# Causal preparations: rests of q and k one batch later in the norm's pauses, output product ahead of q

## The edit

VectorE's `rest` of q and k for batch b - 1 moves into the norm of batch b + 1, one turn later. The subtraction for q stands between the centring and the sum of squares, that for k behind the variance, followed by the first product of q's rotation. The swap product and the sum of q stand in the second norm while ScalarE squares; the rotation of k stays where it was. VectorE's wait for its own last rest at the end of each turn is gone. ScalarE's second parts and GpSimd's rests follow one turn later. The stores' semaphore is split in three, one for each part. TensorE multiplies the output product of batch b + 2 ahead of q and turns it ahead of v; ScalarE evicts it between the two second parts.

```diff
-def layer_norm(dve, ..., act_steps=None, between=None):
+def layer_norm(dve, ..., act_steps=None, between=None, squared=None):
...
         src = cen
+    if squared:
+        squared()
     if act_steps:
         dve.wait_ge(act_steps.sem, act_steps.at(b, f"{tag}_sq"))
...
+def stores_of(k):
+    return sum(p == k for p in PARTS_Q + PARTS_K)
...
-                def project(b, more):
-                    if more:
-                        add(b + 1)
-                        norm_h(b + 1, lambda: turn(b, 0))
-                        norm_x(b + 1, lambda: turn(b, 1))
...
-                    for n, name in enumerate("qk"):
-                        dve.wait_ge(AC.sem, AC.at(b, f"{name}_p0"))
-                        dve.wait_ge(PR.sem, PR.at(b - 1, f"{name}_rest2"))
-                        dve.tensor_tensor(rest[n][:, :], stay[n][:, :], part[n][0][:, :], ALU.subtract)\
-                           .then_inc(*DV(f"{name}_rest"))
-                    dve.wait_ge(DV.sem, DV.at(b, "k_rest"))
+                def rest_of(b, n):
+                    name = "qk"[n]
+                    dve.wait_ge(AC.sem, AC.at(b, f"{name}_p0"))
+                    dve.wait_ge(PR.sem, PR.at(b - 1, f"{name}_rest2"))
+                    dve.tensor_tensor(rest[n][:, :], stay[n][:, :], part[n][0][:, :], ALU.subtract)\
+                       .then_inc(*DR(f"{name}_rest"))
+
+                def project(b, late):
+                    def first_squared():
+                        if late:
+                            rest_of(b - 1, 0)
+                    def first_between():
+                        if late:
+                            rest_of(b - 1, 1)
+                        turn(b, 0, 0)
+                    def second_squared():
+                        turn(b, 0, 1)
+                        turn(b, 0, 2)
+                    def second_between():
+                        for k in range(3):
+                            turn(b, 1, k)
+                    add(b + 1)
+                    norm_h(b + 1, first_squared, first_between)
+                    norm_x(b + 1, second_squared, second_between)
...
             def _(pool):
-                with nc.gpsimd.Fori(0, B - 1) as b:
-                    norms(b + 1)
-                    thirds(b)
+                with nc.gpsimd.Fori(1, B - 1) as b:
+                    root(b + 1, "h")
+                    thirds(b - 1)
+                    root(b + 1, "x")
...
             def _(pe):
                     mm.then_inc(*PE("xt"))
+                    if out_more:
+                        out(b + 2)
                     pe.wait_ge(AC.sem, AC.at(b, "xt"))
...
+                    if out_more:
+                        turn(b + 2)
                     pe.wait_ge(AC.sem, AC.at(b - 1, "v"))
...
                     mm.then_inc(*PE("v"))
-                    if out_more:
-                        out(b + 2)
-                        turn(b + 2)
...
             def _(act):
-                def batch(b, more, out_more):
+                def batch(b, late, more, out_more):
...
                     if more:
                         square_h(b + 1)
+                    if late:
+                        second_part(b - 1, 0)
+                    if out_more:
+                        out(b + 2)
+                    if late:
+                        second_part(b - 1, 1)
                     if more:
                         square_x(b + 1)
+                    first_part(b, 0)
+                    first_part(b, 1)
                     act.wait_ge(PE.sem, PE.at(b, "v"))
                     act.activation(v[:, bass.ds(b * NT, NT), :], v_ps[:, :, :], ACT.Copy).then_inc(*AC("v"))
-                    if out_more:
-                        out(b + 2)
...
```

More of the change, by code:

```diff
@@ L111, with layer_norm @@
                ("a_log", 1), ("g1", 1), ("g2", 1), ("b_ffn1", 4), ("b_ffn2", 1)])
-def layer_norm(dve, steps, pool_steps, b, tag, x, out, st, cen, sq, eps, centre=True, act_steps=None, between=None):
+def layer_norm(dve, steps, pool_steps, b, tag, x, out, st, cen, sq, eps, centre=True, act_steps=None, between=None, squared=None):
     src = x
@@ L185, in store @@
                     if parts[blk] == k:
-                        sp.dma_start(stack_of(scratch, b, blk), self.tiles[n][k][:, :]).then_inc(done, 16)
+                        sp.dma_start(stack_of(scratch, b, blk), self.tiles[n][k][:, :])\
+                          .then_inc(done[k], 16)
     def wait(self, sp):
@@ L238, in _ @@
                 with nc.sync.Fori(0, B - 1) as b:
-                    parts.store(sp, ready, (q_stack, k_stack), b, stored)
-                parts.store(sp, ready, (q_stack, k_stack), B - 1, parts.stored)
+                    parts.store(sp, ready, (q_stack, k_stack), b, [stored] * 3)
+                parts.store(sp, ready, (q_stack, k_stack), B - 1, [parts.stored] * 3)
                 sp.wait_ge(rest_in, 49)
@@ L1146, in causal_prepare @@
         swap_ps = [sc.ps(f"{n}_sw_ps", [P, S]) for n in "qk"]
-        stored = sc.sem("stored")
+        stored = [sc.sem(f"stored{k}") for k in range(3)]
         if way_out:
@@ L1155, in causal_prepare @@
         AN, PR = Steps(sc.sem("act_norm"), "h_sq x_sq"), Steps(sc.sem("pool_rest"), "q_rest2 k_rest2")
-        DV = Steps(sc.sem("dve"), "q_stay q_swap q_turned k_stay k_swap k_turned "
-                                  "q_rest k_rest")
+        DV = Steps(sc.sem("dve"), "q_stay q_swap q_turned k_stay k_swap k_turned")
+        DR = Steps(sc.sem("dve_rest"), "q_rest k_rest")
         PE = Steps(sc.sem("pe"), "xt q q_sw k k_sw v")
-        AC = Steps(sc.sem("act"), "xt v q_p0 k_p0 q_p1 k_p1")
+        AC, A1 = Steps(sc.sem("act"), "xt q_p0 k_p0 v"), Steps(sc.sem("act_p1"), "q_p1 k_p1")
         ident = PACK_F.of(wt, "ident")
@@ L1165, in _ @@
             def _(sp):
-                sp.sem_inc(stored, 1)
+                for k in range(3):
+                    sp.sem_inc(stored[k], 1)
                 def ready(k, name, b):
-                    steps, step = ((AC, "p0"), (AC, "p1"), (PR, "rest2"))[k]
+                    steps, step = ((AC, "p0"), (A1, "p1"), (PR, "rest2"))[k]
                     sp.wait_ge(steps.sem, steps.at(b, f"{name}_{step}"))
-                    sp.wait_ge(stored, 1)
+                    sp.wait_ge(stored[k], 1)
                 with nc.sync.Fori(0, B - 1) as b:
                     parts.store(sp, ready, (q_stack, k_stack), b, stored)
-                parts.store(sp, ready, (q_stack, k_stack), B - 1, parts.stored)
-                sp.wait_ge(stored, 16 * 2 * BLK * (B - 1) + 1)
+                parts.store(sp, ready, (q_stack, k_stack), B - 1, [parts.stored] * 3)
+                for k in range(3):
+                    sp.wait_ge(stored[k], 16 * stores_of(k) * (B - 1) + 1)
             @block.vector
@@ L1181, in _ @@
                 DV.lead(dve)
+                DR.lead(dve)
                 if way_out:
@@ L1192, in add, with norm_h @@
                         dve.tensor_tensor(xb, xb, n_ps[:, :, :], ALU.add).then_inc(*DW("add"))
-                def norm_h(b, between=None):
+                def norm_h(b, squared=None, between=None):
                     if way_out:
@@ L1198, in norm_h, with norm_x @@
                     layer_norm(dve, DN, PO, b, "h", x[:, bass.ds(b * NT, NT), :], h[:, bass.ds(b * NT, NT), :], st,
-                               cen[:, :, :], sq[:, :, :], EPS_LN, act_steps=AN, between=between)
-                def norm_x(b, between=None):
+                               cen[:, :, :], sq[:, :, :], EPS_LN, act_steps=AN, between=between, squared=squared)
+                def norm_x(b, squared=None, between=None):
                     dve.wait_ge(DN.sem, DN.at(b, "h_out"))
@@ L1205, in norm_x, with turn @@
                     layer_norm(dve, DN, PO, b, "x", h[:, bass.ds(b * NT, NT), :], xn[:, :, :], st2, None, sq[:, :, :],
-                               EPS_RMS, centre=False, act_steps=AN, between=between)
-                def turn(b, n):
+                               EPS_RMS, centre=False, act_steps=AN, between=between, squared=squared)
+                def turn(b, n, k):
                     name = "qk"[n]
[L1211 to L1219, removed]
@@ L1221, in project @@
-                def project(b, more):
-                    if more:
-                        add(b + 1)
-                        norm_h(b + 1, lambda: turn(b, 0))
-                        norm_x(b + 1, lambda: turn(b, 1))
-                    else:
-                        turn(b, 0)
-                        turn(b, 1)
-                    for n, name in enumerate("qk"):
-                        dve.wait_ge(AC.sem, AC.at(b, f"{name}_p0"))
-                        dve.wait_ge(PR.sem, PR.at(b - 1, f"{name}_rest2"))
-                        dve.tensor_tensor(rest[n][:, :], stay[n][:, :], part[n][0][:, :], ALU.subtract)\
-                           .then_inc(*DV(f"{name}_rest"))
-                    dve.wait_ge(DV.sem, DV.at(b, "k_rest"))
+                    if k == 0:
```

(65 more changed lines are left out.)

## What the kernel has to compute

```python
x = x + _L0_attn_a_ref(_layernorm(x), ...)   # its output product runs inside the layer 2 preparation
x = x + _L0_ffn_ref(_layernorm(x), ...)      # layer 2, and again as layer 4
...
def _mha(x, w_qkv, w_o):                     # x is _rmsnorm(_layernorm(x), g1)
    q, k, v = jnp.split(x @ w_qkv, 3, axis=-1)
    q, k, v = (to_heads(q), to_heads(k), to_heads(v))
    q = _rope(q, cos, sin)
    k = _rope(k, cos, sin)
    scores = jnp.einsum('bhqd,bhkd->bhqk', q, k) / jnp.sqrt(jnp.float32(HD))
```

## Where the time went without the edit

| what | us |
|---|---|
| median of three runs | 2891.19 (2886.99 to 2901.08) |
| the profiled execution | 2887.43 |
| its span | 2885.7 |
| VectorE busy in the span | 2045.7 (71%) |
| layer 2 preparation, first to last VectorE instruction | 746.61 to 867.98 |
| layer 4 preparation, the same | 2190.75 to 2299.07 |
| 780 to 800, in layer 2: PE, VectorE, ScalarE, GpSimd busy | 13.09, 16.43, 7.58, 6.38 of 20.00 |
| 2240 to 2260, in layer 4: the same | 13.43, 16.15, 7.17, 6.20 of 20.00 |
| skip addition x + h at 759.89, with no GpSimd rest in that turn yet | 0.68 |
| skip addition x + h at 788.23, GpSimd's rest of k starting at 788.92 | 1.28 |

### Its profile

How to read it: one execution, slowest core, us unless ns; L and a number is a source line. 1 busy time by engine, 2 the same in 40 slices (tenths; PEclk the granted TensorE clock), 3 DMA queues, 4 the chain that set the end, 5 groups by cost and what they waited for, 6 DMA issues and landing times. The chain is left out here.

```text
span 2885.7 us, 44190 instructions
## 1 busy us (share of the span) xinstructions
PE 1978.1 (69%) x10732; PEld 674.0 (23%) x10732; DVE 2045.7 (71%) x4222; ACT 1281.0 (44%) x1571; POOL 911.7 (32%) x1072
## 2 busy tenths in 40 slices
PE   4479999998667888861316766666676588887622
PEld 2112222211232222241201111111132222222321
DVE  6637777778576787757266888989935677776671
ACT  5778999995433454500014333333123335554000
POOL 2210000000132333310227888888811313332102
PEclk7789999999777999955657777777688789998555
DMA  4332111111142111120300000000001411110203
GB/s 150 90 92 62 57 53 56 56 38 32 48 113 56 46 47 42 36 91 0 106 0 0 1 0 0 0 0 0 0 0 44 130 40 46 46 47 30 87 0 106
DMA packets 131987, 133.56 MB, mean 46 GB/s; under 512 B 18240, under 2 KB 120768, under 8 KB 131648
## 3 DMA queue, kind: packets, MB, share of 16 engines
q1 hardware_dynamic: 130624, 129.95, 15.4%
q0 software_dynamic: 1280, 2.62, 0.3%
HBM read 68.80 MB, written 57.02 MB: 44 GB/s over the span
## 5 line engine op out<-in xcount | busy, mean ns | idle before, releaser
L606 ACT ACTIVATE h_pr<-h_s 128x1024 f32<-128x1024 f32 x512 | 498.0, 1022 | 97.5 <-PE h_s L645 86.2
L945 ACT ACTIVATE layer_attn_pr<-layer_attn_s 128x1024 f32<-128x1024 f32 (+2 forms) x384 | 327.7, 882 | 335.1 <-PE layer_attn_s L995 334.8
L699 DVE TENSOR_REDUCE h_top<-h_m 128x1 f32<-128x512 f32 x512 | 333.7, 681 | 104.7 <-PE h_m L622 103.8
L2317 POOL TENSOR_TENSOR all_v<-ss_st,ss_c_sb 128x512 f32<-128x512 f32 x256 | 328.7, 1296 | 75.3 <-DVE ss_st L2254 71.5
L930 POOL TENSOR_SCALAR_AFFINE_SELECT layer_attn_pr<-layer_attn_pr 128x256 f32<-128x256 f32 (+1 forms) x384 | 185.5, 483 | 497.2 <-ACT layer_attn_pr L945 497.0
L967 PE MATMUL layer_attn_m<-layer_attn_ks,layer_attn_qs 64*128 64x128 bf16 (+3 forms) x1024 | 278.4, 315 | 50.0 <-DVE layer_attn_top L1075 37.6
L1075 DVE CUSTOM_DVE_ANT_0 layer_attn_masked_m<-layer_attn_m,layer_attn_ramp 128x384 bf16<-128x384 f32 (+1 forms) x512 | 303.2, 614 | 13.2 <-PE layer_attn_m L967 6.1
L2254 DVE TENSOR_TENSOR_SCAN ss_st<-ss_decay,ss_u 128x512 f32<-128x512 f32 x256 | 310.0, 1211 | 0.0
L658 PE MATMUL h_o<-h_pr,h_vq 128*32 128x512 f32 x2048 | 274.5, 608 | 0.5 <-ACT h_pr L606 0.5
L645 PE MATMUL h_s<-h_qs,h_ks 64*128 64x512 bf16 x1024 | 222.9, 386 | 6.9 <-ACT h_pr L606 5.6
L1071 DVE TENSOR_REDUCE layer_attn_top<-layer_attn_m 128x2 f32<-128x256 f32 (+1 forms) x256 | 142.9, 560 | 104.0 <-PE layer_attn_m L971 98.9
(11 more groups left out here) (349 smaller groups left out, 3185.1 us busy)
## 6 DMA issues: line engine op xcount, KB each, us to landing
layer_attn_qs<-stack_q SPq DMA_DIRECT2D x128, 98.0 KB
h_ks<-stack_k SPq DMA_DIRECT2D x128, 96.0 KB
stack_q<-heads_layer_q_part SPq DMA_DIRECT2D x96, 128.0 KB, 2.3
stack_k<-heads_layer_k_part SPq DMA_DIRECT2D x96, 128.0 KB, 2.3
layer_attn_ks<-stack_k SPq DMA_DIRECT2D x128, 96.0 KB
expert_planes<-layer_experts_in_zeros SPq DMA_DIRECT2D x16, 512.0 KB, 2.9
h_qs<-stack_q SPq DMA_DIRECT2D x64, 98.0 KB
stack_q<-heads_h_q_part SPq DMA_DIRECT2D x48, 128.0 KB, 2.3
```

Source lines behind the costliest of these rows:

```text
L606: act.activation(pr[2 * (p % 2) + p2][:, :, :], s_ps[p2][:, :, :], ACT.Exp, scale=1.0)\
L699: dve.tensor_reduce(top[g % 2][:, j % 2, j // 2, qt:qt + 1], m_ps[(g + n) % 2][:, :], AX.X, ALU.max, negate=True).then_inc(m_read, 1)
L945: act.activation(pr_of(g, u)[:, :, 0:w], s_ps[u % 2][:, :, 0:w], ACT.Exp, scale=SCALE)\
L2317: pool.tensor_tensor(hc[j % HC], st[j % STATES][:, :], c_sb[f][:, :], ALU.mult)\
```

## Timing with the edit

New time over old: 0.9945, so faster.

The changed kernel takes 2879.26 us (median of five, 2872.82 to 2883.43) against 2891.19 us before: a ratio of 0.9945, interval 0.9925 to 0.9966, so 10 to 22 us faster. (The time of the kernel before is the median of five executions too.) The profiled execution took 2879.32 us. Its total for VectorE is nearly the old one, and GpSimd's grew from 911.7 to 922.0 us.

A forecast was written before the change was run, and what follows sets the result against it. VectorE was taken to set the turn in both preparations. Layer 2 gives 1.9 x 7 = 13 us, layer 4 1.6 x 7 = 11, stage ends 1 each: 26 from 2891, so 2865 us, range 2852 to 2880.

The forecast's parts named there:

- The collisions: Both preparations: GpSimd's second rests, moved beside the norm's output and q's sum, may hit two VectorE instructions: 0.2 to 0.3 us more a turn.
- The two pauses: Layer 2 turn, VectorE's two waits for ScalarE's squares: filling them with moved work credited with 0.6 and 0.8 us.
- The ends of the stages: End of each preparation, layers 2 and 4: the earlier turn of x gives 1 us each.
- The edge of the loop: VectorE's wait at the loop's edge for its own last rest goes, giving about 0.7 us a turn.
- TensorE comes late in layer 4: Layer 4: q and k products have less time before VectorE wants them, some 0.2 us a turn at the lower clock.

## Review

### Why the prediction came out as it did

**The sum.** 26 us was forecast, 12 measured, with an interval of 10 to 22. 2879 lies in the range of 2852 to 2880, 1 us from its upper end. The kernel is faster because VectorE sets the turn of both preparations and lost its pauses: with GpSimd's subtractions cut to a column in both kernels, so that nothing collides with them, the new order takes 12.29 us a turn in layer 2 where the old one takes 13.53. The direction and the places of the gain were right. The collisions were priced much too low, the two pauses were credited with 0.4 us a turn too much, and a loss outside the preparations was missing. That the time still lies in the range is in part luck: the ends of the stages gave 3.3 us more than forecast, and without them it would have been 2882 or 2883.

In what follows the rest of q or k is VectorE's subtraction of the first bf16 part, a second rest is GpSimd's subtraction of the second part, and the root is GpSimd's inverse root of a norm's variance, for which the norm's output waits.

**The edge of the loop (0.7 us a turn forecast): right in size.** VectorE's wait for its own last rest kept the next turn 1.35 us behind (1.24 in layer 4); now the next turn starts after 0.60. Alone, though, it is worth that only in layer 2. With the wait alone removed from the old kernel, layer 2's turn fell from 14.13 to 13.31 us and layer 4's rose from 12.64 to 12.82, because VectorE then ran into GpSimd's subtractions twice.

**The two pauses (0.6 and 0.8 forecast): 0.5 and 0.5.** The first goes from 1.46 us between the starts of the centring and the sum of squares to 1.54, with an instruction of 0.60 inside. In the second the swap product does not follow the norm's output closely (0.26 us idle, with or without a collision): norm's output to sum of squares took 1.48, and takes 2.30 in the changed kernel with GpSimd's second rests cut, with 1.33 us of work moved in. Over the fourteen turns these 0.4 us come to 5 or 6 us.

**The collisions (0.2 to 0.3 us a turn more, forecast): the step that failed.** The prediction said that the cost of meeting GpSimd's second rests "stays and may hit two instructions instead of one: 0.2 to 0.3 more a turn". It gave no price to the other direction, that a moved VectorE instruction holds up GpSimd's root. VectorE's skip addition and its norm's output, with two SBUF operands each, met a second rest and were done 0.55 us after its end (before, 788.96 to 789.51; changed, 793.60 to 794.15). The old place cost 0.6 us in layer 2, since the addition started 0.42 us into the second rest of q (787.81) and had only its remainder to sit out. The new place costs twice. The output of the norm starts 0.06 us after the second rest of q, and waits for nearly all of it: 0.95 us. And VectorE's rest of k, moved behind the variance, holds up GpSimd's root by 0.49 us (1.50 instead of 1.01), just when VectorE will need it. Between variance and norm's output 1.79 us pass, where the work there (2.04 before, less 1.33 moved out, plus 0.60 moved in) would take 1.31: another 0.48. Together 1.43 against 0.60 before, 0.8 more a turn and not 0.25.

With GpSimd's second rests cut to a column the turn of the changed kernel fell from 13.24 to 12.29 us in layer 2 and from 11.62 to 10.79 in layer 4; with q's product with the cosine ahead of the rest of k the root fell from 1.50 to 1.01 and the turn of layer 2 to 12.87.

In layer 2 the account of a turn closes: 0.75 at the edge + 0.52 + 0.51 in the pauses + 0.59 (the skip addition, free again) less 0.48, 0.94 and 0.1 of small gaps is 0.9, as measured. In layer 4 it closes too: 0.64 at the edge, 0.45 and 0.53 in the pauses and 0.89 from the centring, free again, less 0.86 at the norm's output, 0.56 ahead of it and 0.08 of small gaps is 1.0. There the second rests cost what they cost before, and the time lost ahead of the norm's output, where the root is held up, is what came on top: 0.5 more a turn. Over both layers the collisions cost some 6 us more than forecast (0.6 us a turn in layer 2, 0.3 in layer 4), the largest single part of the missing gain and the main cause that 12 us came instead of 26; the pauses come next.

How long VectorE waits is not the same beside each GpSimd instruction. The norm's output waited for the second rest of q to its end: 793.60 plus 0.55 is the end of the norm's output. Beside the root (128x4) VectorE did not wait: with q's product with the cosine first, the rest of k, started 0.56 us after the root, took 0.68 us while the root ran on.

**TensorE comes late in layer 4 (0.2 us a turn forecast): hardly.** Before, the granted clock was 0.79 from 2240 to 2260 in layer 4, against 0.82 from 780 to 800 in layer 2. Five of seven turns kept 11.6 to 11.7 us, the others 10.67 (the first, with nothing from a batch before) and 11.86. q's product starts 0.94 us after the transposes of x end, where it was 1.79 (x is evicted 0.13 us after them instead of 0.99), as ScalarE's second casts no longer stand in front. In the old kernel TensorE was itself close to setting layer 4's turn: with GpSimd's second rests cut there, 0.89 us of collision vanished, waits for TensorE such as 0.80 us for the swap product took its place, and the turn stayed at 12.38 to 12.64. So layer 4 gained 1.0 us a turn from the new order as a whole, and nothing from the edge alone.

**The ends of the stages (1 us each forecast): more.** From the last norm's output to the first memset of the attention 19.21 us went down to 16.68 in layer 2, and 19.96 to 17.19 in layer 4: 2.5 and 2.8. All of it lies ahead of the last twelve stores: SyncE starts to issue them 8.8 us before that memset in both kernels, and 10.45 us after the norm's output before but 7.91 in the changed kernel (11.20 and 8.44 in layer 4). In layer 2 the last q product's result is used 1.14 us sooner (4.15 us behind the norm's output, before 5.29). And ScalarE casts q's first part 0.04 us after its sum ends, where it was 1.68, with the eviction of v in front.

**The term that was missing: code that moved.** The change makes VectorE's program 30 instructions longer ahead of layer 2's routing, and its search loop then loses 0.23 us at each of 14 edges, 3.3 us. Thirty idle instructions in the old kernel did the same to it (0.51 us), and 34 more in the changed kernel brought it back to 0.27. No row of the trace of before hints at this.

**The balance.** The two stages gave 8.7 + 10.1 = 18.8 us, and the routing took 3.3 back: 15.5, inside the interval. The rest of the way to 12 is not resolved: in the eight profiles of this case the stretch from the attention's first memset to the first norm output of the expert preparation behind it took 365.6 to 371.4 us in layer 2, and to the last such output 413.6 to 418.8 in layer 4, code that no kernel here changed, and the kernel before ranges over 20 us by itself. The changed kernel with its code shifted by those 34 idle instructions came to 0.9931 of the kernel before, 20 us less.

### What to carry to other kernels

Before an instruction is moved into a pause, look at which engine works during that pause: here a VectorE instruction with two SBUF operands lost up to 0.95 us beside a GpSimd subtraction of 1.15, and one put ahead of a GpSimd step that VectorE needed next held that step up by 0.49. Try one with a PSUM operand in such a place (the swap product took its usual 0.69 us beside GpSimd's subtraction for k), if that operand is there in time: setting q's product with the cosine ahead of the rest of k was worth 0.36 us a turn in layer 2, and nothing in layer 4, where VectorE then waited for TensorE. And compare stage by stage after a change, the untouched stages too: the routing's search loop, 2.59 us from turn to turn, took 2.82 only because its code moved.

### What the runs showed of the hardware that was not expected

- An idle gap of 0.27 us at the edge of a VectorE loop became 0.50 with the code 30 instructions later, and 0.27 again with 64.
- A mean over four values a partition, 0.17 us alone and with one SBUF operand, took 0.52 (layer 2) and 0.80 (layer 4) beside GpSimd's subtraction, in the run without the edge's wait.
- GpSimd's root of 128x4 took 1.50 us when VectorE's subtraction (two SBUF operands) had started 0.06 us ahead of it, and 1.01 in the same place with VectorE's product with the cosine (one operand in PSUM) ahead of it; a VectorE subtraction that began 0.56 us into it was not delayed.
